# Moving the layer norm's statistics of the last four batches between the mask pairs of an attention stage

## The diff under test

Of the eight tiles of batches 4 to 7, four had their statistics in steps 2 and 3 of batch 0 and four in steps 0 and 1 of batch 1. Now six stand in batch 0 after step 1, that is between the first two mask pairs, and two in step 3 of batch 0. `variance_of_x(2)` stays in step 2 of batch 1. GpSimd's `rsqrt(2)` goes from after `lower(1, 2)` to after `lower(2, 0)`, VectorE's `off_mean(2)` from step 3 of batch 1 to step 2 of batch 2. ScalarE waits for it before the norm of batch 4 instead of before the norm of batch 3.

```diff
--- before.py
+++ after.py
@@ -853,6 +853,8 @@
                     if isinstance(b, int) and b < 2:
 
                         act.wait_ge(mean_off_done, b + 1)
+                    if b == X_PARTS[2][0]:
+                        act.wait_ge(mean_off_done, len(X_PARTS))
                     if after_first(b):
 
                         act.wait_ge(xT_done, b)
@@ -993,7 +995,6 @@
                 body(0, first=True)
                 body(1)
 
-                act.wait_ge(mean_off_done, len(X_PARTS))
                 for b in range(2, B - 1):
                     body(b)
                 body(B - 1, last=True)
@@ -1188,6 +1189,8 @@
                     if not first:
                         context(pool, b - 1, 0)
                     lower(b, 0)
+                    if b == 2:
+                        rsqrt(2)
                     if b in FINAL:
                         places(pool, FINAL[b])
                         if last:
@@ -1206,8 +1209,6 @@
                     if last:
                         deviation2(pool, BEGIN[b])
                     lower(b, 2)
-                    if b == 1:
-                        rsqrt(2)
                     if b in FINAL and not last:
                         keys(b + 1, 0)
                     elif not last and not first:
@@ -1365,14 +1366,10 @@
                         if s % QT == 0:
                             for t in range(QT):
                                 mask_scores(b, s + t, False)
-                        if isinstance(b, int) and b == 1:
-
-                            if s < 2:
-                                sums(2, NT - 4 + 2 * s, NT - 2 + 2 * s)
-                            elif s == 2:
-                                variance_of_x(2)
-                            else:
-                                off_mean(2)
+                        if (b, s) == (1, 2):
+                            variance_of_x(2)
+                        if (b, s) == (2, 2):
+                            off_mean(2)
                         if s == 0 and b in FINAL:
                             invert(dve, FINAL[b])
                         if s == 1 and b in BEGIN:
@@ -1409,11 +1406,12 @@
                     if s % QT == 0:
                         for t in range(QT):
                             mask_scores(0, s + t, True)
-                    if s > 1:
-                        t0 = NT - 8 + 2 * (s - 2)
-                        sums(2, t0, t0 + 2)
+                    if s == 3:
+                        sums(2, NT - 2, NT)
                     sink_zeros(0, s)
                     find_lowest(0, s)
+                    if s == 1:
+                        sums(2, NT - 8, NT - 2)
                 body(1)
                 dve.memset(stand[:], 0.0).then_inc(route_set, 1)
                 dve.tensor_copy(base, first_row).then_inc(based, 1)
```

## The computation

```python
def reference(x, ctx, mask, g_xattn, g_ffn, ...):   # x (8, 256, 256), ctx (8, 77, 256), all float32
    x = x + tanh(g_xattn[0]) * attention(layernorm(x), ctx, mask)   # 16 heads of 16, weights 256x256
    x = x + tanh(g_ffn[0]) * experts(layernorm(x))                  # 4 experts, top 2, silu(x w1) * (x w3) @ w2
    return x

def layernorm(x, eps=1e-05):
    m = mean(x, axis=-1)
    v = var(x, axis=-1)
    return (x - m) / sqrt(v + eps)
```

## The kernel as it stood

| | before |
|---|---|
| median of 3 runs | 482.38 us (481.15 to 483.15) |
| the profiled execution | 483.17 us, span 481.3 us |
| PE (TensorE) busy | 460.1 us, 96% |
| DVE (VectorE) busy | 376.4 us, 78% |
| ACT (ScalarE) busy | 306.9 us, 64% |
| POOL (GpSimd) busy | 198.0 us, 41% |
| granted TensorE clock | mean 0.987 of full speed |

### Profiler output for the unedited kernel

One profiled execution on the slowest core, in us unless ns is written; L12 is line 12 of the kernel. 1 busy time (PEld: TensorE's weight loads), 2 busy tenths in 40 slices (PEclk: granted clock), 3 DMA queues, 4 the chain that ended last, 5 costly groups with the idle time before them and its releaser, 6 DMA issues.

```text
span 481.3 us, 11535 instructions
## 1 busy us (share of the span) xinstructions
PE 460.1 (96%) x3720; PEld 433.3 (90%) x3720; DVE 376.4 (78%) x849; ACT 306.9 (64%) x768; POOL 198.0 (41%) x208
## 2 busy tenths in 40 slices
PE   7989899989989999999999999999999999999995
PEld 5768788777778999999999999999999999999894
DVE  1597988978974888877888888888878878877771
ACT  2455465564437666886767767768767777776782
POOL 4657786599783052531146333303303302311312
PEclk9999999999959999999999999999999999999998
DMA  9619998752113113122114132122202102102212
GB/s 256 166 38 388 380 422 328 315 214 80 46 56 121 29 45 67 26 68 46 14 33 91 14 79 37 20 35 47 23 23 44 22 22 33 22 14 34 24 11 24
DMA packets 33824, 45.22 MB, mean 94 GB/s; under 512 B 10211, under 2 KB 30427, under 8 KB 33541
## 3 DMA queue, kind: packets, MB, share of 16 engines
q1 hardware_dynamic: 25999, 35.21, 21.8%
q0 software_dynamic: 6704, 9.04, 11.1%
q10 hardware_dynamic: 1072, 0.35, 0.4%
HBM read 32.92 MB, written 21.82 MB: 114 GB/s over the span
## 4 chain that ended last, share of the span: by engine, by line
PE 60%; DVE 24%; ACT 5%; issue 5%; POOL 2%; DMA 1%; ACTq 1%; DVEq 1%; SPq 0%; POOLq 0%
PE ps_rows L1801 18%; PE ps_wide L1821 6%; PE ps_probT L1801 6%; PE ps_misc L1821 6%; DVE w_lo L1439 5%; PE ps_wide L1630 4%; DVE w_lo L1435 3%; PE ps_misc L1652 3%; PE ps_rows L1850 2%; DVE score L1349 2%; PE ps_misc L1581 2%; DVE ps_rows L1444 2%; DVE hid_lo L1448 2%; ACT hid_hi L1036 2%; PE ps_probT L1607 2%
## 5 line engine op out<-in xcount | busy, mean ns | idle before, releaser
L1262 POOL DMA_INDIRECT out_x<-y_out,meta x35 | 63.9, 1825 | 190.7 <-ACT y_out L1058 185.7
L1439 DVE TENSOR_TENSOR w_lo<-w,w_hi 128x512 fp32r<-128x512 f32 x152 | 104.3, 686 | 13.7 <-issue 6.6
L1801 PE MATMUL ps_rows<-xt_hi,w_hi 128*128 128x256 f32 x384 | 110.8, 288 | 0.2 <-DVE xt_lo L1453 0.2
L1801 PE MATMUL ps_rows<-xt_hi,w_lo 128*128 128x256 f32 x384 | 108.8, 283 | 0.0
L1801 PE MATMUL ps_rows<-xt_lo,w_hi 128*128 128x256 f32 x384 | 108.8, 283 | 0.0
L1007 ACT CAST w_hi<-w 128x512 fp32r x152 | 95.2, 627 | 4.2 <-issue 4.0
L1801 PEld LDWEIGHTS ps_rows<-xt_hi,w_hi 128*128 128x128 f32 x384 | 73.6, 192 | 0.4 <-DVE xt_lo L1453 0.4
L1801 PEld LDWEIGHTS ps_rows<-xt_lo,w_hi 128*128 128x128 f32 x384 | 73.7, 192 | 0.0
L1801 PEld LDWEIGHTS ps_rows<-xt_hi,w_lo 128*128 128x128 f32 x384 | 73.6, 192 | 0.0
L1021 ACT ACTIVATE act_g<-ps_rows 128x256 f32<-128x256 f32 x96 | 37.3, 389 | 30.2 <-PE ps_rows L1801 25.0
L1448 DVE TENSOR_TENSOR hid_lo<-ps_rows,hid_hi 128x256 fp32r<-128x256 f32 x96 | 40.6, 423 | 16.0 <-ACT hid_hi L1036 16.0
(11 more groups left out here) (245 smaller groups left out, 1159.1 us busy)
## 6 DMA issues: line engine op xcount, KB each, us to landing
grouped<-in_pad SPq DMA_DIRECT2D x1, 10296.0 KB
w<-in_L_ffn_w SPq DMA_DIRECT2D x8, 1024.0 KB, 12.4
w2s<-in_L_ffn_w SPq DMA_DIRECT2D x4, 1024.0 KB, 13.7
xg<-grouped SPq DMA_DIRECT2D x16, 256.0 KB, 2.7
out_x<-xall SPq DMA_DIRECT2D x8, 256.0 KB, 8.4
xall<-in_x SPq DMA_DIRECT2D x1, 1024.0 KB, 12.7
xall<-in_x SPq DMA_DIRECT2D x1, 768.0 KB, 7.9
ctxT<-in_ctx_t SPq DMA_DIRECT2D x2, 308.0 KB, 5.3
```

Source lines behind the costliest of these rows:

```text
L1262: pool.indirect_dma_start(out, bass.IndirectOffsetOnAxis(ap=meta[:, s % 2, t, E:E + 1].bitcast(U32), axis=0), y_out[:, s % 2, t, :], None, ...
L1439: dve.tensor_tensor(w_lo[:, f % NB], unit_weights(e, f), w_hi[:, f % NB].bitcast(F32), ALU.subtract).then_inc(w_lo_done, 1)
L1801: mm = pe.matmul(ps_gu[f % NB][:, m, 0:n], lhs, rhs[:, a, c, 0:n], start=(k == 0), stop=(k % (3 * DC) == 3 * DC - 1), skip_group_check=True)
```

## Timing with the edit

About level: a run takes 0.38% less time than it did.

| | before | after |
|---|---|---|
| median | 482.15 us (481.15 to 483.15, 12 runs) | 480.00 us (478.92 to 481.24, 12 runs) |
| ratio | | 0.9962, 95% interval 0.9949 to 0.9976 |
| the profiled execution | 483.17 us, span 481.3 us | 481.24 us, span 478.9 us |

A forecast was written before the change was run, and what follows sets the result against it. TensorE, in program order, was taken to bound the attention stage; gaps of 0.6 + 0.63 + 1.13 = 2.4 us close, about 2.0 us pass the gates, and 482.4 - 2.1 = 480.3 us, between 478.9 and 482.3 in 8 cases of 10.

The forecast's parts named there:

- TensorE's gaps as the measure, instead of VectorE's freed time: Attention stage, batches 1 and 2: VectorE is freed of over 6 us, but only TensorE's idle gaps count, 2.4 us.
- 0.6 + 0.63 + 1.13 = 2.4 us: Gain expected from TensorE's waits at 38.60 (0.6 of 0.98 us), 49.07 (0.63 us) and 51.71 us (1.13 us).
- The first gap: TensorE's 0.98 us wait for GpSimd at 38.60 us: 0.6 us goes, as GpSimd's bias additions to x begin sooner.
- Power and offset in batch 2 cost nothing: Batch 2: the 1.66 us power precedes a subtraction read some 3 us later; the offset has over 1 us in hand.
- The feared way to the other side: Batch 2: power and offset collide with GpSimd's subtractions and VectorE's minima, closed gaps reopen, 1 us on top: 483.4 us.
- the scatter at 105.54 begins as the padding transfer ends: GpSimd's first scatter: the transfer does not move, so GpSimd waits there and is on its old clock through batch 6.
- about 2.0 us of the gain pass this point: Gates at 126.03 us: they had idled 2.04 us, so about 2.0 us of the gain get past them.
- lies in the expert stage, whose work does not change: After the gates at 126.03 us: order as before, the remaining expert work unchanged, so 482.4 - 2.1 = 480.3 us.

## Looking back

### Why the prediction came out right, and which of its steps did not

The forecast was 480.3 us for 482.4, a gain of 2.1 us; measured were 480.00 against 482.15 us, and in a later series of runs 479.28 against 481.96. The main cause of the outcome is that short waits of TensorE in batches 1 and 2 of the attention stage went: the turn (transposition) of batch 3's x began 2.6 us earlier (51.71 to 49.13 us), and TensorE, busy for 96% of the span, bounds most of what follows. The forecast lies that close to the first series in part by luck, as two steps about the later scatter were off and the clock was left out.

- **TensorE's gaps as the measure, instead of VectorE's freed time: right.** The forecast counted only the time that TensorE stood idle, as it runs in program order and bounds the stage. VectorE was rid of over 6 us there. The sum of the gaps, 0.6 + 0.63 + 1.13 = 2.4 us, met 2.6. With the statistics alone moved, the turn came 1.2 us earlier (481.17 against 482.62 us); with the power and the offset alone moved, 2.0 us earlier (479.62 us). Counted from an equal start and without a stretch of half clock that fell into the second of these profiles, that is 1.0 and about 2.1 us. So the wait for the power was the larger part.
- **The first gap: right in size, wrong in its cause.** It was to shrink by 0.6 us since GpSimd would begin to add the biases to x sooner. It shrank by 0.64 us. The addition did begin 0.5 us sooner, but the pair of additions took 3.61 instead of 3.06 us and ended when it had ended before. What got shorter was the subtraction behind it, 1.21 instead of 1.77 us.
- **Power and offset in batch 2 cost nothing: right.** They took 1.67 and 0.28 us, and TensorE had no gap from 38.07 us through batch 2. The feared way to the other side, that the closed gaps open again one batch later, did not come.
- **"the scatter at 105.54 begins as the padding transfer ends": wrong.** The transfer meant is the 10 MB fill of `grouped`, for which GpSimd's first scatter waits. The 0.18 us of idle time before the scatter was the plain cost of issuing; with the fill issued much earlier the scatter of the kernel before still had 0.18 us, and the time did not move (ratio 0.9995, 0.9983 to 1.0007). The last packet of the fill had ended at 102.8 us. A scatter that the fill released began 1.3 to 1.4 us behind the last packet (104.9 to 106.14 us, and 102.7 to 104.08), so here there was about 1.4 us to spare.
- **"about 2.0 us of the gain pass this point", the gates of batch 7: the mis-sized step.** The gates are the shares of the chosen experts. They were only 0.70 us early in one profile of the changed kernel and 2.69 us in the other. The fill ended 2 us later in the first, so GpSimd idled 3.32 us before the scatter, against 1.48 us in the second. The forecast had the 2.04 us that GpSimd idled before these gates take up such a wait. In both profiles this idle time was used up, but the way from the scatter to the gates got only 1.2 to 1.3 us shorter (20.49 us before, 19.19 and 19.26 after). So a wait of 1.3 us was free: relative to the turn of x the gates came 74.4 us later in the second profile and 74.4 with the fill out of the way. Beyond that it counts nearly in full: with the fill delayed so that the scatter came 8.7 us later, the gates came 7.75 us later and the kernel took 487.79 us, 8.5 more, a part of it at a lower clock.
- **The rest "lies in the expert stage, whose work does not change": missed the clock.** In the profile of before TensorE ran at 1.2 GHz from 134 to 144 us, in the two of the changed kernel until 141 us or not at all. The same piece of work at the end of the attention stage took 7.95, 6.89 and 5.75 us. It differs between runs of one kernel, and the kernel before with an early fill also had the 5.75 us. In the first profile it hid most of what the late fill had taken. Whether the change also makes the fall of the clock rarer is open.

Where the fill was out of the way on both sides, the change gave 2.63 us (481.96 to 479.33). In the later series, with the fill in its old place, it gave 2.68 us (481.96 to 479.28), and in the first 2.15. A late fill in some of the first series' runs would explain the smaller figure, but that is not shown: one of five profiles with the fill in its old place had it late, and runs without a profile do not tell. The intervals of the two ratios, 0.9949 to 0.9976 and 0.9922 to 0.9960, overlap.

### What to carry to other kernels

When work leaves a full engine, add up the idle times of the engine that bounds the stage, behind the waits that this work feeds; that sum is about what can be gained, here 2.4 us of more than 6 freed, and 2.6 measured. Then look for what does not move along: a transfer on its own clock that a later step waits for. An idle time of 0.18 us before an issue does not show that such a transfer ends there; only its last packets do, and here there was about 1.4 us to spare. Idle time further on takes up a delay only in part, here 1.3 of 2.04 us. One profile can hold two accidents of a microsecond or two that cancel, so take a second before you explain a loss.

### What the runs showed of the hardware

The clock of TensorE differs between runs of one kernel: of eight runs of the changed kernel in the later series two had a mean granted clock of 0.999 or more and took 477.77 and 477.96 us, the others 0.989 to 0.994 and 479.2 to 480.0. Most of the half-clock stretches began in the idle-ridden end of the attention stage (before, TensorE was busy 1.25 of the 2 us ahead of the fall), but the same idleness did not bring one in the second profile of the changed kernel. In two of eight profiles the clock was also at half for some microseconds between 34 and 38 us, behind 2 us with TensorE busy for 1.25 and 1.26, and six profiles with the same 1.25 or 1.26 us there kept the full clock.

A transfer's end is ragged: the 10 MB fill ended 2 us apart in two profiles of one kernel, and 1 MB more of filling moved it by 8.7 us, with the DMA engines at a quarter of their time from 104 to 108 us and four packets of the fill in flight.

VectorE and GpSimd hold each other up. In the routing of batch 6 a comparison of 128x64 on VectorE took 3.18 us before, and ended just as GpSimd had finished three of its own instructions in a row:

```profile
116.69 3.18 DVE L398 TENSOR_TENSOR not_less<-logits 128x64 f32<-128x64 f32 x1
```

```profile
116.77 0.63 POOL L312 TENSOR_TENSOR ctxn<-weighed,rden 128x256 f32<-128x256 f32 x1
117.34 1.22 POOL L1181 TENSOR_TENSOR score<-score,lowest 128x616 f32<-128x616 f32 x1
118.52 1.26 POOL L1175 TENSOR_TENSOR xall<-xall,row_in 128x512 f32<-128x512 f32 x1
```

In the changed kernel the same comparison ran in 0.23 us, and the collision had moved on to an instruction that took 0.18 us before:

```profile
116.45 0.23 DVE L398 TENSOR_TENSOR not_less<-logits 128x64 f32<-128x64 f32 x1
...
119.15 2.19 DVE L414 TENSOR_TENSOR pick<-order,small 128x32 f32<-128x32 f32 x1
```

The Trainium skill, "SBUF — State Buffer", section "Who interferes with whom", says that a VectorE instruction with two SBUF inputs contends with a GpSimd instruction that reads SBUF, and calls the hold on the ports that the two share an exclusive lock. The traces agree: both of these have two SBUF inputs, while the reductions to the lowest score, with one, took 0.73 to 0.80 us wherever they fell in the lines read. One input alone is no safeguard, though: the TENSOR_SCALAR of line 438, 128x4 with one tensor as its input, took 0.16 us before and 1.71 us in the changed kernel, where it ended together with a subtraction of GpSimd.
